# Quantised attention: the bias of a tile's exponentials computed by ScalarE instead of VectorE

**Profiler page.** How to read it: one execution, slowest core, us unless ns; L and a number is a source line. 1 busy time by engine, 2 the same in 40 slices (tenths; PEclk the granted TensorE clock), 3 DMA queues, 4 the chain that set the end, 5 groups by cost and what they waited for, 6 DMA issues and landing times. The chain is left out here.

```text
span 3288.4 us, 50427 instructions
## 1 busy us (share of the span) xinstructions
PE 2645.9 (80%) x19857; PEld 1698.7 (52%) x19857; DVE 2445.4 (74%) x3300; ACT 1720.7 (52%) x1717; POOL 1612.6 (49%) x710
## 2 busy tenths in 40 slices
PE   6899999999999994879952767766766677667689
PEld 3566666656656663567741344444444444444356
DVE  5466666666575663229995999999999999999742
ACT  3333334333333431015541788888888888888720
POOL 0122322322232321006672788888888888888810
PEclk9899999999999996889975898999999999998889
DMA  3000000000000002223432788788778878887620
GB/s 130 1 19 2 19 2 19 20 2 19 2 18 2 1 2 75 91 97 94 116 83 77 142 161 159 147 155 165 141 149 153 165 139 151 155 161 139 119 68 11
DMA packets 714302, 276.97 MB, mean 84 GB/s; under 512 B 655568, under 2 KB 695632, under 8 KB 713680
## 3 DMA queue, kind: packets, MB, share of 16 engines
q1 hardware_dynamic: 714064, 273.74, 39.8%
HBM read 95.75 MB, written 20.63 MB: 35 GB/s over the span
## 5 line engine op out<-in xcount | busy, mean ns | idle before, releaser
L1711 DVE CUSTOM_DVE_ANT_0 a_sc<-a_banks,a_sq 128x1536 f32<-128x1536 f32 (+1 forms) x800 | 1284.3, 1655 | 16.9 <-PE a_banks L1760 13.7
L1645 POOL TENSOR_SCALAR a_pt<-a_pp 128x3072 bf16<-128x3072 uint8 x400 | 1091.2, 2751 | 240.3 <-DMA a_pp<-a_pi 222.2
L1658 ACT ACTIVATE a_pi<-a_sc,a_nb 128x2888 uint8<-128x2888 f32 x400 | 1076.0, 2691 | 241.0 <-DVE a_nb L1679 235.6
L1760 PE MATMUL a_banks<-a_kb,a_qb 128*128 128x512 f16 (+1 forms) x2304 | 627.6, 383 | 367.3 <-DVE a_mx L1711 354.4
L311 POOL TENSOR_TENSOR a_big<-a_big 128x2400 f32<-128x2400 f32 x32 | 168.4, 5261 | 910.2 <-ACT a_big L671 910.2
L1797 PEld LDWEIGHTS a_banks<-a_vb,a_pt 128*128 128x128 bf16 (+1 forms) x9216 | 366.1, 97 | 215.6 <-POOL a_pt L1645 44.2
L1760 PEld LDWEIGHTS a_banks<-a_kb,a_qb 128*128 128x128 f16 x2304 | 166.0, 99 | 548.6 <-DVE a_mx L1711 429.9
L1797 PE MATMUL a_banks<-a_vb,a_pt 128*128 128x16 bf16 (+1 forms) x9216 | 381.1, 171 | 30.6 <-POOL a_pt L1645 30.4
L396 PE MATMUL a_banks<-a_QT,a_KT 128*128 128x400 f32 (+1 forms) x768 | 277.9, 514 | 0.9
L533 DVE SCALAR_TENSOR_TENSOR a_big<-a_banks,a_krs,a_mt 128x400 f32<-128x400 f32 (+1 forms) x384 | 241.3, 633 | 43.0 <-PE a_banks L396 31.5
L410 PE MATMUL a_banks<-a_big,a_V 128*128 128x400 f32 (+1 forms) x768 | 270.1, 504 | 0.0
(11 more groups left out here) (248 smaller groups left out, 3278.5 us busy)
## 6 DMA issues: line engine op xcount, KB each, us to landing
a_cx<-in_ctxT SPq DMA_DIRECT2D x8, 1444.0 KB, 5.9
a_kb<-k_split SPq DMA_DIRECT2D x16, 722.0 KB, 4.7
a_kl<-k_split SPq DMA_DIRECT2D x16, 722.0 KB, 6.9
kv_ctx<-in_ctxT SPq DMA_DIRECT2D x20, 512.0 KB, 4.5
k_split<-kv_kT SPq DMA_DIRECT2D x80, 128.0 KB, 2.4
m_wi<-in_wi SPq DMA_DIRECT2D x8, 1024.0 KB, 8.5
m_wo<-in_wo SPq DMA_DIRECT2D x8, 1024.0 KB, 10.9
a_pp<-a_pi SPq DMA_TRANSPOSE x400, 3.7
```

The costliest lines, as they stand in the source:

```text
L1645: pool.tensor_scalar(pt[:, g], pp[:, g].bitcast(U8).rearrange("p b (q s) -> p b s q", s=2), 1.0, 0.0, ALU.mult, ALU.add).then_inc(conv_don ...
L1658: act.activation(pi[:, g, 0:RK], sc[:, (NR * t + g) % NPAIR, :], ACT.Exp, bias=nb[:, t % 2:t % 2 + 1], scale=1.0, accum_out=sums[:, j % 3, ...
L1711: dve.tensor_tensor_reduce(sc[:, (NR * t + g) % NPAIR, UAT[s]:UAT[s] + w], flat[:, s * 3 * BANK:s * 3 * BANK + w], sq[:, column[t]:column[ ...
L1760: mm = pe.matmul(psum[:, b, 0:w], qb[:, par, g, qt * P:(qt + 1) * P], kb[:, par, at:at + w], start=True, stop=True)
```

**Starting point.**

- time, median of 3 runs: 3297.55 us (3297.44 to 3300.93)
- the profiled execution's own time: 3290.12 us
- span of its profile: 3288.4 us
- TensorE matmul busy: 2645.9 us (80%)
- VectorE busy: 2445.4 us (74%)
- ScalarE busy: 1720.7 us (52%)
- GpSimd busy: 1612.6 us (49%)
- VectorE's scaling passes, line 1711: 800 instructions, 1284.3 us busy, 16.9 us idle before them
- GpSimd's conversions, line 1645: 400 instructions, 1091.2 us busy, 240.3 us idle before them
- ScalarE's exponentials, line 1658: 400 instructions, 1076.0 us busy, 241.0 us idle before them

**Task.**

```python
q = _fq_sym(q * scale, axis=-1)      # rounded to -127..127 times a scale per query and head
k = _fq_sym(k, axis=-1)
v = _fq_sym(v, axis=2)
attn = jnp.einsum('bhqd,bhkd->bhqk', q, k)
attn = jax.nn.softmax(attn, axis=-1)
attn = _fq_unsigned(attn, axis=-1)   # the largest weight of a row becomes 255, the rest is rounded
out = jnp.einsum('bhqk,bhkd->bhqd', attn, v)
```

**Modification.** ScalarE computes the bias of a tile itself, as an Identity activation with scale -1 and a bias tile that GpSimd has filled with ln 255, right before the tile's exponentials. VectorE no longer has the bias instruction; its maximum waits until ScalarE has read the maximum of two tiles earlier.

```diff
+        ln255 = sp.sb("ln255", [P, 1])
...
             pool.memset(pi[:, :, RK:], 0).then_inc(set_up, 1)
+            pool.memset(ln255[:, :], LN255).then_inc(set_up, 1)
...
                 j = group_at[t]
+                if t == 0:
+                    act.wait_ge(set_up, 2)
+                act.wait_ge(max_found, t + 1)
+                act.activation(nb[:, t % 2:t % 2 + 1], top[:, t % 2:t % 2 + 1], ACT.Identity, bias=ln255[:, :],
+                               scale=-1.0).then_inc(bias_done, 1)
                 act.wait_ge(bias_done, t + 1)
...
                 dve.wait_ge(a_done, NU * (t + 1))
+                if t >= 2:
+                    dve.wait_ge(bias_done, t - 1)
                 dve.tensor_reduce(top[:, t % 2:t % 2 + 1], mx[:, t % 2, :], AX.X, ALU.max).then_inc(max_found, 1)
-
-            def bias(t):
-
-                dve.wait_ge(max_found, t + 1)
-                if t >= 2:
-                    dve.wait_ge(exp_done, NR * (t - 1))
-                dve.tensor_scalar(nb[:, t % 2:t % 2 + 1], top[:, t % 2:t % 2 + 1], -1.0, LN255,
-                                  ALU.mult, ALU.add).then_inc(bias_done, 1)
...
-                    if u == 1 and t:
-                        bias(t - 1)
...
             largest(NTILE - 1)
-            bias(NTILE - 1)
```

**Effect.** The kernel now needs 0.6% less time.

The changed kernel takes 3279.67 us (median of 6 runs, 3275.43 to 3287.59), the kernel before in the same comparison 3299.72 us (6 runs, 3297.44 to 3305.54). The ratio is 0.994, with a 95% interval of 0.9925 to 0.9954: the change makes the kernel faster by 0.46 to 0.75%, 15 to 25 us. The profiled execution took 3280.13 us, its span is 3278.4 us.

The account below looks back on a forecast made before the run. The prediction took VectorE to set the pace in the quantised attention. It subtracted 6 + 4 + 1 = 11 us from 3297.55 us and forecast 3287 us, between 3278 and 3297.

Parts of the forecast that it names:

- VectorE's instruction: Quantised attention: the bias leaves VectorE's order, saving 0.06 us per tile rather than 0.15, about 6 us for 100 tiles.
- waits that the earlier exponentials take away: TensorE waits 30.4 us for conversions, VectorE 13.7 us for scores; earlier exponentials should remove perhaps 4 us.
- the drain: End of the quantised attention, paced by GpSimd's conversions: earlier exponentials should take 1 us off.
- ScalarE has room: Quantised attention: four exponentials fill 10.8 us of a 13.0 us tile; ScalarE's own small instruction adds about 0.24 us.
- The rival: Identity displaces Exp's table: two 1.28 us loads per tile, kernel about 3370 us; little chance, slower overall 0.05.
- the head start: Each tile's exponentials start some 1.2 us earlier, with transposes and GpSimd's conversions; buys nothing in the steady order.

**Why the prediction was nearly right.**

The prediction was 3287 us, from 6 us for VectorE's instruction, 4 us for waits that the earlier exponentials take away and 1 us at the drain, 11 us in all. The time came out at 3279.67 us, faster as forecast and within 3278 to 3297, but the gain by the medians is 20 us (18 us against the 21 later runs of before). The three terms of the sum account for 13 us of it in the traces; the range held by 1.7 us only, because of a further gain that the prediction has no term for.

The main cause has two halves of nearly the same size, and both act through VectorE, which sets the pace of the quantised attention (the stage, from its first to its last read-out). The bias instruction left VectorE's order: 5.9 us of the stage (1287.9 to 1282.0 us beside VectorE's idle time, mean of two traces each). And ScalarE's exponentials start 1.23 us earlier, so that TensorE and VectorE stall less at the three tiles where the load of the next head and a load of keys for the left-over tiles (the 32 queries of each head beyond six full tiles) are issued together and the transposes behind them come late: idle time 17.25 to 10.75 us, 6.5 us. Together that is 12.4 us of the stage.

- **That the instruction costs 0.06 us, not the 0.15 us it lasts: right.** The gap to the next pass gave 6 us for 100 tiles, the traces show 5.9. With the two loads issued one tile apart, so that the stalls are gone with and without the change, it shortens the stage by 5.7 us.
- **That ScalarE has room and Identity needs no table: right.** The Identity lasts 0.294 us, a little over the 0.24 us taken, and in the stage there is one table load for 400 exponentials and 100 Identities. The rival, that Identity would displace Exp's table and bring the kernel to 3370 us, did not occur. The Trainium skill, ScalarE: Activation LUTs, section "Table sets: the hidden batching unit", says that cheap functions such as identity are in every set; the trace agrees, with that one load of 1283 ns.
- **That the head start takes 4 us of the waits away: right in kind, too small.** It took 6.5 us. This is the term of the sum that was mis-sized most. The prediction counted some seven waits of TensorE and gave the head start about half a microsecond of each. But three of them, at the collisions of the two loads, make 12.6 of the 15.8 us that TensorE waits in the stage, and VectorE's stalls there shrank by 2.2, 2.6 and 1.5 us. Why two of them shrank by more than the head start was not tried. That the collisions are the cause is shown: with the left-over loads one tile later and the kernel otherwise unchanged, the idle time fell to 5.6 us and the kernel took 3280.24 us.
- **That the two terms simply add: only while the head start is there.** With VectorE relieved but the exponentials held until the old moment, the kernel took 3299.05 us against 3297.71 before, and the idle time rose to 21.6 us. VectorE came earlier to stalls whose end, as I read it, the loads and transposes set, and waited there. With the bias also on VectorE and the early start kept, the kernel took 3292.42 us.
- **That the drain brings 1 us: right in kind, a little too large.** From VectorE's last read-out to TensorE's last product of weights and values it is 20.6 us in both traces before, 19.9 and 20.1 us after, 0.6 us less. From the last read-out to the end of the span it is 185.5 and 185.0 us before, 183.9 and 184.1 us after, 1.2 us less; the other 0.6 us lie in code behind the attention, which the change doesn't touch.

Stage and all that follows it sum to 13.6 us; 4 to 6 us of the gain by the medians are not found there. If the traces stand for the other runs, they lie ahead of the stage, in code that the change doesn't touch, where two traces of the same kernel differ by 12.5 us (stage beginning at 1798.2 and 1810.7 us). The traces show no order by the change: it begins at 1801.7 and 1798.5 us in the changed kernel, and between 1804.6 and 1809.7 us in the four kernels with one thing altered. Whether the change shifts that part, or the scatter of a few runs does, stays open.

**What to carry to other kernels.**

Here the price of a tiny instruction on the engine that sets the pace was the time by which it put off the next one, 0.06 us, and not its own length of 0.15 us; read that gap in the timeline. The early start of an engine with time to spare brought nothing in the steady order, but was a cushion where a transfer came late; look for the few places where waits bunch up, and what was issued just before them. Moving one group of loads by one tile did as much as the whole change (3280.24 against 3279.67 us), and once it is done the change is worth only the 6 us of its instruction in the stage.

**What was not expected of the hardware.**

The first attention does not take the same time in each execution. Two traces of the kernel before, by the start of each batch's context load from the third on: 223.8 to 935.8 us in the first, 226.3 to 944.1 us in the second, 712.0 against 717.8 us for the same five batches, with no instruction changed. In the second trace a batch takes 143.4 to 144.3 us, in the first 141.0 to 144.4 us. In the traces of the six other kernels and runs, whose code is the same up to there, the five batches take 712.1 to 717.7 us. By the start of the quantised attention the two traces are 12.5 us apart, more than half of what the change brings, so a gain of this size is better read from the stage in two traces than from the spans.
